# Second convolution's table: a plane's neighbouring products on the upper and the lower 64 rows of TensorE

## The diff under test

The weights of odd pieces go to partitions 64 to 127 and those of even pieces stay in 0 to 63; each plane and pair of pieces shares a column range. Every tile is copied twice side by side before it is turned, so that the turned tile stands in both halves. A product then names the 64 partitions of its half for both operands, where it named all 128. The clearing of weights and turned tiles is gone, with its two semaphores, and the weights come in 20 transfers where there were five.

```diff
-                self.wsb = sb(st, "wsb", [P, K3, fo])
-                self.tiles = sb(st, "tiles", [P, TB, kin])
+                self.tiles = sb(st, "tiles", [P, TB, 2, kin])
...
+                most = max(hi - lo for lo, hi in self.pieces)
+                self.wsb = sb(st, "wsb", [2 * kin, KD, banks // 2, most, fo])
...
             def sync(self, sp):
 
-                sp.wait_ge(sem("z_cleared"), 1)
-                sp.sem_inc(sem("z_cleared"), -1)
-                cut = [K3 * n // self.n_blocks for n in range(self.n_blocks + 1)]
-                for a in range(self.n_blocks):
-                    sp.dma_start(self.wsb[0:self.kin, cut[a]:cut[a + 1], :],
-                                 self.w_dram.rearrange("k i o -> i k o")[:, cut[a]:cut[a + 1], :]).then_inc(self.stored[a].sem, 16)
...
+                for plane in range(KD):
+                    for n, (lo, hi) in enumerate(self.pieces):
+                        r0, k0 = n % 2 * self.kin, plane * KD * KD
+                        sp.dma_start(self.wsb[r0:r0 + self.kin, plane, n // 2, 0:hi - lo, :],
+                                     self.w_dram.rearrange("k i o -> i k o")[:, k0 + lo:k0 + hi, :]).then_inc(self.stored[plane].sem, 16)
...
                     for k in range(TB):
-                        last = pe.transpose(self.acc[1][0:self.kin, k // 4, k % 4 * P:(k % 4 + 1) * P], self.tiles[:, k, :], ident[:, :])
+                        last = pe.transpose(self.acc[1][:, k // 4, k % 4 * P:(k % 4 + 1) * P],
+                                            self.tiles[:, k, :, :].rearrange("p s i -> p (s i)"), ident[:, :])
...
                             for n, (lo, hi) in enumerate(self.pieces):
-                                cols = self.wsb[:, plane * KD * KD + lo:plane * KD * KD + hi, :].rearrange("i k o -> i (k o)")
-                                ins = pe.matmul(self.acc[g][:, n, 0:(hi - lo) * self.fo], self.turned[:, k, :], cols, start=True, stop=True)
+                                rows = slice(n % 2 * self.kin, (n % 2 + 1) * self.kin)
+                                cols = self.wsb[rows, plane, n // 2, 0:hi - lo, :].rearrange("i k o -> i (k o)")
+                                ins = pe.matmul(self.acc[g][:, n, 0:(hi - lo) * self.fo], self.turned[rows, k, :], cols, start=True, stop=True)
...
-            def clear(self, v):
-                v.memset(self.turned[:, :, :], 0.0)
-                v.memset(self.wsb[:, :, :], 0.0).then_inc(dve_step, 1)
...
             def scalar(self, a):
-                a.wait_ge(sem("z_tile_cleared"), 1)
-                a.sem_inc(sem("z_tile_cleared"), -1)
                 with a.Fori(0, NB) as it:
-                    a.copy(self.tiles[:, :, :], self.arr[:, bass.ds(it * TB, TB), :]).then_inc(act_step, 1)
+                    a.copy(self.tiles[:, :, :, :], self.arr[:, bass.ds(it * TB, TB), :].unsqueeze(2).to_broadcast([P, TB, 2, self.kin])).then_inc(act_step, 1)
...
-                    a.copy(self.turned[0:self.kin, 0:4, :].rearrange("i k n -> i (k n)"), self.acc[1][0:self.kin, 0, :])
-                    a.copy(self.turned[0:self.kin, 4:TB, :].rearrange("i k n -> i (k n)"),
-                           self.acc[1][0:self.kin, 1, 0:(TB - 4) * P]).then_inc(act_step, 1)
+                    a.copy(self.turned[:, 0:4, :].rearrange("i k n -> i (k n)"), self.acc[1][:, 0, :])
+                    a.copy(self.turned[:, 4:TB, :].rearrange("i k n -> i (k n)"),
+                           self.acc[1][:, 1, 0:(TB - 4) * P]).then_inc(act_step, 1)
```

More of the change, by code:

```diff
@@ L1582, in __init__ @@
                 for k in self.stored:
-                    k.base += 16 * (NT + 1)
+                    k.base += 16 * (NT + len(self.pieces))
             def sync(self, sp):
-                sp.wait_ge(sem("z_cleared"), 1)
-                sp.sem_inc(sem("z_cleared"), -1)
-                cut = [K3 * n // self.n_blocks for n in range(self.n_blocks + 1)]
-                for a in range(self.n_blocks):
-                    sp.dma_start(self.wsb[0:self.kin, cut[a]:cut[a + 1], :],
-                                 self.w_dram.rearrange("k i o -> i k o")[:, cut[a]:cut[a + 1], :]).then_inc(self.stored[a].sem, 16)
-                for a in range(self.n_blocks):
-                    sp.wait_ge(self.stored[a].sem, self.base[a] + 16)
+                for plane in range(KD):
[3 more added lines that the diff above has]
+                                     self.w_dram.rearrange("k i o -> i k o")[:, k0 + lo:k0 + hi, :]).then_inc(self.stored[plane].sem, 16)
+                for plane in range(KD):
+                    sp.wait_ge(self.stored[plane].sem, self.base[plane] + 16 * len(self.pieces))
                 sp.sem_inc(sem("z_weights_in"), 1)
@@ L1648, in vector @@
                         for plane in range(KD):
-                            v.wait_ge(self.stored[plane].sem, it * (16 * TB) + (16 * k + 16 + self.base[plane]))
+                            v.wait_ge(self.stored[plane].sem, it * (16 * TB) + (16 * (k + len(self.pieces)) + self.base[plane]))
                             v.sem_inc(dve_step, 1)
@@ L1681, in scalar @@
                             if plane < self.n_blocks:
-                                a.wait_ge(self.stored[plane].sem, it * (16 * TB) + (16 * k + 16 + self.base[plane]))
+                                a.wait_ge(self.stored[plane].sem, it * (16 * TB) + (16 * (k + len(self.pieces)) + self.base[plane]))
                                 a.sem_inc(act_step, 1)
@@ L1709, in scalar @@
                 for n in range(self.n_blocks):
-                    a.wait_ge(self.stored[n].sem, self.base[n] + 16 * (NT + 1))
+                    a.wait_ge(self.stored[n].sem, self.base[n] + 16 * (NT + len(self.pieces)))
         def stage_targets(tt, key, pseudo, spread, deg, pool):
@@ L1879, in _ @@
                 def _(v):
-                    table.clear(v)
                     table.vector(v)
```

## The computation

```python
def spline_conv(x, row, col, basis, idx, W, b):     # x: [6250, 64], W: [125, 64, 64]
    N = x.shape[0]
    Fout = W.shape[2]
    z = jnp.einsum('ni,kio->nko', x, W).reshape(N * K, Fout)    # the table
    gathered = z[col[:, None] * K + idx]
    msg = jnp.einsum('es,eso->eo', basis, gathered)
    out = jax.ops.segment_sum(msg, row, num_segments=N)
    ...
h = jax.nn.elu(spline_conv(h, row, col, basis, idx, stn1_w, stn1_b))
h = jax.nn.elu(spline_conv(h, row, col, basis, idx, stn2_w, stn2_b))   # this one
```

## Where the time went without the edit

| what | value |
|---|---|
| device time, median of 3 runs | 12618.34 us (12607.03 to 12618.74) |
| profiled execution, its own time | 12618.56 us |
| span of the profiled execution | 12616.8 us |
| this stage, from the first turned tile to the last copy | 2257 to 2997 us of the span |
| products of this stage (line 1621) | 1960 instructions, 673.9 us busy |
| drains on VectorE (line 1633) | 490 copies, 250.5 us busy |
| stores of this stage | 245 of 800 KB |

### One profiled run, no edit

How to read it: one execution, slowest core, us unless ns; L and a number is a source line. 1 busy time by engine, 2 the same in 40 slices (tenths; PEclk the granted TensorE clock), 3 DMA queues, 4 the chain that set the end, 5 groups by cost and what they waited for, 6 DMA issues and landing times. The chain is left out here.

```text
span 12616.8 us, 82629 instructions
## 1 busy us (share of the span) xinstructions
PE 3962.2 (31%) x19153; PEld 2596.1 (21%) x19153; DVE 5345.2 (42%) x6339; ACT 2582.5 (20%) x3818; POOL 6532.0 (52%) x6784
## 2 busy tenths in 40 slices
PE   2667501896333333344000100010002000015877
PEld 2555401453111111244000100010001000003544
DVE  6222285334555555277455322222223466652111
ACT  0333253232222322111000011100110233320000
POOL 0666576002777777374777477747773655540000
PEclk9555555897555555577555555555555555557899
DMA  6000022666888888200666311121111222225899
GB/s 276 3 3 3 12 91 78 230 269 229 270 265 267 266 265 270 55 0 0 176 188 187 67 38 37 36 20 38 37 37 18 60 80 80 81 70 200 323 384 359
DMA packets 586456, 1693.37 MB, mean 134 GB/s; under 512 B 267163, under 2 KB 321858, under 8 KB 568289
## 3 DMA queue, kind: packets, MB, share of 16 engines
q0 software_dynamic: 292720, 608.23, 18.7%
q1 hardware_dynamic: 229648, 722.30, 15.7%
q10 hardware_dynamic: 63952, 361.30, 7.3%
HBM read 1016.07 MB, written 675.24 MB: 134 GB/s over the span
## 5 line engine op out<-in xcount | busy, mean ns | idle before, releaser
L1991 POOL DMA_INDIRECT ring<-tab_gat,at x2352 | 2235.8, 951 | 1082.5 <-issue 719.7
L706 POOL DMA_INDIRECT ring<-z_stn,at x1568 | 1508.2, 962 | 1406.2 <-POOLq L703 912.0
L2159 PE MATMUL keys<-spot,ones 128*128 128x128 f32 x6 | 2.3, 487 | 3766.2 <-PEq L2158 3766.2
L1503 PE MATMUL pair_acc<-pair_w,pair_cell 32*112 32x384 f32 (+1 forms) x1120 | 780.3, 878 | 1261.3 <-PEq L1500 1261.3
L560 POOL DMA_INDIRECT sorted<-rows,at x784 | 759.3, 968 | 761.8 <-POOLq L558 528.5
L706 POOL DMA_INDIRECT ring<-z_conv,at x784 | 767.4, 979 | 386.7 <-issue 249.9
L1082 POOL DMA_INDIRECT adj<-val_a,at_a x784 | 766.0, 977 | 335.3 <-issue 255.2
L1249 PE MATMUL acc<-tile,parts 128*96 128x448 f16 (+1 forms) x3430 | 729.4, 361 | 257.5 <-DVE parts L1173 139.8
L2159 PEld LDWEIGHTS keys<-spot,ones 128*128 128x128 f32 x6 | 1.5, 311 | 3766.9 <-issue 3766.9
L2085 DVE COPY peak<-peak 128x6 f32<-128x6 f32 x112 | 19.8, 176 | 1672.4 <-DVEq L2084 1672.4
L878 PE MATMUL acc<-tail,hot 128*128 128x49 f32 (+4 forms) x588 | 145.8, 432 | 1797.9 <-PEq L876 1797.9
(11 more groups left out here) (453 smaller groups left out, 10619.7 us busy)
## 6 DMA issues: line engine op xcount, KB each, us to landing
tile<-adj SPq DMA_DIRECT2D x490, 784.0 KB, 21.4
z_stn<-block ACTq DMA_DIRECT2D x245, 800.0 KB, 3.3
z_conv<-pair_block ACTq DMA_DIRECT2D x224, 700.0 KB, 6.2
run_gat<-out_rows SPq DMA_DIRECT2D x56, 1596.0 KB, 5.5
adj<-zero SPq DMA_DIRECT2D x49, 1568.0 KB, 38.6
run_basis<-out_rows SPq DMA_DIRECT2D x28, 1750.0 KB, 5.8
ring<-tab_gat,at POOLq DMA_INDIRECT x2352, 2.4
run_gat<-out_rows SPq DMA_DIRECT2D x56, 672.0 KB, 3.1
```

Of the source, the lines that this page charges most:

```text
L706: g.indirect_dma_start(out=view(bufs[b], k), out_offset=None, in_=table, in_offset=bass.IndirectOffsetOnAxis(ap=at[n][b][:, k:k + 1], axis ...
L1503: last = pe.matmul(self.acc[g][0:self.nodes, n, 0:(hi - lo) * self.fo], self.cell[:, :], cols, start=True, stop=True)
L1991: g.indirect_dma_start(out=ring[b][:, k, :], out_offset=None, in_=tab_gat, in_offset=bass.IndirectOffsetOnAxis(ap=at[b][:, k:k + 1], axis= ...
```

## A guess before measuring

TensorE paces the planes before; stores and ScalarE, near 2.1 us, after. 145 us saved there, about 10 from the clearing, some 3 given back: 152 less, taken as 148, so 12470 us, range 12425 to 12610.

## Measured

New time over old: 0.9825, so faster.

The changed kernel takes 12394.24 us, median of four runs (12386.02 to 12405.84). Its ratio to the kernel before is 0.9825, 95% interval 0.9807 to 0.9842: 224 us less than the 12618.54 us of before in the same comparison. The trace's span is 12391.3 us.

A forecast was written before the change was run, and what follows sets the result against it.

The forecast's parts named there:

- The main cause: Table stage between turnings: TensorE's products set the pace; on different row halves they overlap, 2.69 us a plane becoming 1.35 at best.
- the new bound: Within the stage, the pace passes from TensorE to stores and ScalarE, near 2.1 us a plane, saving 145 us.
- The small terms: Clearing ahead of the weight load goes, about 10 us saved with its handshakes; wider tile copies give back some 3 us.
- The rest of the program: Work ahead of and behind the stage: the forecast has no term for it; its sum is 152 us less, taken as 148.
- The feared clock loss: TensorE in the stage, with gaps and half-height products, falls from a granted 0.95 to 0.50.
- The strongest other way: In the stage, lower clock with partial overlap: 3.2 us a plane, adding 125 us, 12740 us; slower given 0.14.

The follow-up runs named there:

- run 43: Not a label; 43 is microseconds. That run: the kernel after, with SyncE starting the plane stores, ScalarE only counting its part; 12324.49 us, ratio 0.9788.

## Looking back

### Why the time came out 76 us under the prediction

**The main cause was named.** The prediction said that TensorE's products set the pace before and that products on the two row halves may run side by side. They do: a plane's eight instructions took 2.69 us and now cover 1.67 us, and planes follow each other in 1.94 us on average. Over the 238 steps from plane to plane within the seven groups that is 238 × 0.75 = 179 us, and the stage as a whole became 181 us shorter (180 us when both kernels were traced again). With every product on the lower 64 rows the kernel took 13186 us and a plane 5.33 us; at the same granted clock, 0.50, the changed kernel's lower half takes its share of a plane in 2.56 us and the upper half its larger share in 2.77 us, side by side. The gain is the overlap, not the smaller product. The Trainium skill, "TensorE: Matmul & The Clock Gate", section Part 3, says that matmuls on different row groups run concurrently. The trace agrees, with a factor of 1.92 for a plane; it is not 2 because the halves have 768 and 832 of the 1600 columns.

**The step that failed was the size of the new bound.** The prediction read two limits from the rows, 2.0 us a plane for the stores and about 1.9 us for ScalarE, and then put the pace at 2.1 us, above both; no row stands behind that margin. The pace was the lower limit of the two: ScalarE's cycle measured 1.91 us, and planes came 1.94 us apart on average. A store at the measured 413 GB/s needs 1.98 us, but within a group the stores only fell behind, landing 3.6 us after issue early and 5.6 us late, without holding up a plane, and they caught up before the next group. So the saving from plane to plane had been forecast at 145 us and measured 179.

**The small terms were near.** Without the clearing the first turning comes 10 us sooner, as forecast. Wider tile copies were to give back 3 us; each of the six gaps between groups grew by about 1 us (14.6 to 15.2 us before, 15.1 to 16.4 after), some 6 us in all, and the stage's ends gave back another 2. Together with the 179 us this makes the 181.

**The rest of the program was put at nothing.** The forecast counted the stage alone. Of the 225 us between the two traces, 181 lie in the stage. Another 13 us lie ahead of it, where the granted clock of an unchanged linear stage is 0.50 in one execution and 0.86 in another, and when both kernels were traced again these 13 us stood on the other side: scatter. Behind the stage lie 31 us, of which 22 are in the gathers from the table. They took 2038 and 2042 us in the two traces of before and 2014 to 2020 us in all five traces of kernels with 64-row products, so these 22 us come with the change, and their cause stays open. The last 9 us were a loss of 16 in the second pair of traces, and there the two times were 172 us apart. A range with a low end 45 us below the predicted time had no room for a term 34 us off, 22 us in another stage and a scatter of that size.

**The feared clock loss did not come, but it exists.** The strongest other way was that TensorE, with gaps and half-height products, falls to the lower clock. With both halves at work the clock was 1.00 inside a group although TensorE was busy for only 8.3 of 10 us. With products on the lower half alone it stayed at 0.50 over 1374 us, though TensorE was busy for 1319 of them. So in these runs the products with gaps had the full clock, and those without gaps, on one half, had not.

**What bounds the stage now.** Within a group it is ScalarE's cycle of 1.91 us, with the stores close behind. With the stores started by SyncE in ScalarE's place the drains come 1.69 us apart until the stores lag by some 8 us, and then 2.05 us apart at a DMA share of 1.02; the mean within a group stays at 1.92 us. Of the 49 us that the stage gained in that run 43 came from the gaps between groups, 8 to 9 us instead of 15 to 16.

### What to carry to other kernels

Where a product uses half the rows and TensorE paces the loop, the unused half is worth up to a factor of two of TensorE's time (1.92 here, where the wider half sets it), and the gain ends at the next limit. Read that limit from the rows and add no margin that no row shows; transfers that are buffered and get a pause now and then may lag for a while, and then it is not they that set the pace. Before forecasting a small change of a long program, look how much the untouched stages scatter between executions, and leave room for it in the range.

### What was not expected of the hardware

Half-height float32 products in one half alone, busy for 1319 of 1374 us, were granted 0.50 of the clock throughout; the full-height products of before and the pairs of halves were granted 1.00 inside a group. And the halves do not have to alternate in the program: with a plane's two lower products first and its two upper ones second, the eight instructions took 1.68 us, as with the alternating order (1.67 us), and the first upper one started 0.014 us after the first lower one.
